# Stacks of four heads built by twelve two-part transfers instead of transfers and spreading products

## The edit

The four parts lie in one tile, and a transfer copies a query part and a key part of one head together, 32 rows of two times 576 values, into one block of both stacks: three transfers for a head, twelve in all, each of twice the bytes of one before. Each head has its own semaphore. The selection matrices, their products and the copies of their results are gone. The first three maxima of head 1 also use the high parts alone. Four narrow score steps of the first pair of heads stand among the wide ones in the lists. Nine filling products stand between the maxima where three stood. In the late stage the tiles A and D are exchanged.

```diff
-NATURAL = [(0, c) for c in QUERY_CHUNKS[0]]
-MOVED = (2, 3)
-PICKS = 2 * 6 + 1
+NATURAL = [(h, c) for h in (0, 1) for c in QUERY_CHUNKS[0]]
+MOVED = (0, 1, 2, 3)
+PARTS_OF = {"q lo": 0, "q hi": 1, "k lo": 2, "k hi": 3}
+STACK_ROWS = [("q hi", "k hi"), ("q lo", "k hi"), ("q hi", "k lo")]
+STACK_AT = [0, 2, 1]
...
-        ("max", 0, 1): 1, ("max", 0, 0): 2}
+        ("max", 0, 2): 2, ("max", 0, 0): 2, ("max", 0, 1): 2, ("max", 1, 2): 2, ("max", 0, 3): 1}
...
-FOUR_PE = """q A, k B, vT C, max 0 2 D, max 0 1 A, sq 1 B, sk 1 C, max 0 0 D, max 1 0 A, max 1 1 B, sk 0 C, max 1 2 D, sq 0
-A, max 1 4 B, max 1 3 C, row 0 0 D, max 0 3 A, max 2 0 B, st 0 0 4 D, max 3 1 C, max 3 2 A, st 0 0 2 B, max 2
-2 D, max 2 1 C, st 0 0 1 A, max 3 0 B, st 0 0 3 D, st 0 0 0 C, max 0 4 A, row 0 1 B, max 2 3 D, max 3 3 C, row
-1 0 A, st 0 1 2 B, max 3 4 D, st 0 1 3 A, max 2 4 C, st 0 1 1 B, st 0 1 0 D, st 0 1 4 A, pv 0 3 C, pv 0 1, pv
-0 2, den 0 2, den 0 1, den 0 0, pv 0 4, pv 0 0, st 1 0 3 A, st 1 0 2 D, st 1 0 0 B, st 1 0 4 C, row 1 1 A,
-proj 0 D, st 1 0 1 B, st 1 1 0 A, st 1 1 1 C, st 1 1 2 D, st 1 1 3 B, qka 0 A, st 1 1 4 C, pv 1 0 D, den 1 0,
-den 1 1, den 1 2, pv 1 4, pv 1 2, pv 1 1, pv 1 3, qkx 1 A, qka 1, proj 1 D
+FOUR_PE = """q A, k B, vT C, max 1 0 A, max 1 1 B, max 0 2 D, max 0 1 C, max 0 0 A, max 1 2 B, max 0 3 D, row 0 0 C, max 0
+4 A, max 1 3 B, max 1 4 D, st 0 0 1 C, st 0 0 0 A, max 2 0 B, max 2 1 C, row 1 0 D, max 2 2 A, st 0 0 2 B, max
+3 1 D, st 0 0 3 C, max 3 2 A, st 1 0 0 B, max 3 0 D, st 0 0 4 C, max 3 3 A, st 1 0 2 B, row 0 1 D, max 2 3 C,
+st 1 0 3 A, st 1 0 4 B, st 0 1 2 D, max 2 4 C, st 0 1 3 A, max 3 4 B, st 0 1 1 D, st 0 1 0 C, st 0 1 4 A, row
+1 1 B, pv 0 3 D, pv 0 2, den 0 1, den 0 2, den 0 0, pv 0 1, pv 0 4, pv 0 0, st 1 1 4 A, st 1 1 3 B, st 1 0 1
+C, proj 0 D, st 1 1 1 B, st 1 1 0 A, st 1 1 2 C, qka 0 D, den 1 2 A, den 1 0, pv 1 0, den 1 1, pv 1 3, pv 1 2,
+pv 1 4, pv 1 1, qkx 1 D, qka 1, proj 1 A
...
-q, k, vT, sq 1, sk 1, sk 0, sq 0, row 0 0, ex 0 0 4, ex 0 0 2, ex 0 0 1, ex 0 0 3, ex 0 0 0, row 0 1, row 1 0,
-ex 0 1 2, ex 0 1 3, ex 0 1 1, ex 0 1 0, ex 0 1 4, ex 1 0 3, ex 1 0 2, ex 1 0 0, row 1 1, ex 1 0 4, ex 1 0 1,
-ex 1 1 0, ex 1 1 1, ex 1 1 2, ex 1 1 3, qkh 0, ex 1 1 4, qkh 1
+q, k, vT, row 0 0, ex 0 0 1, ex 0 0 0, row 1 0, ex 0 0 2, ex 0 0 3, ex 1 0 0, ex 0 0 4, ex 1 0 2, row 0 1, ex
+1 0 3, ex 1 0 4, ex 0 1 2, ex 0 1 3, ex 0 1 1, ex 0 1 0, row 1 1, ex 0 1 4, ex 1 1 4, ex 1 1 3, ex 1 0 1, ex 1
+1 1, ex 1 1 0, ex 1 1 2, qkh 0, qkh 1
...
-low q, low k, max 0 2, max 0 1, max 0 0, max 1 0, max 1 1, max 1 2, max 1 4, max 1 3, max 0 3, max 2 0, max 3
-1, max 3 2, max 2 2, max 2 1, max 3 0, max 0 4, max 2 3, max 3 3, max 3 4, max 2 4, den 0, att 0, sum 1 0 1,
+low q, low k, max 1 0, max 1 1, max 0 2, max 0 1, max 0 0, max 1 2, max 0 3, max 0 4, max 1 3, max 1 4, max 2
+0, max 2 1, max 2 2, max 3 1, max 3 2, max 3 0, max 3 3, max 2 3, sum 1 0 1, max 2 4, max 3 4, den 0, att 0,
 sum2 0, sum 1 0 0, sum 1 1 0, sum 1 1 1, stack 0, den 1, att 1, sum2 1, stack 1
...
-sum 0 0 1, sum 0 0 0, sum 0 1 1, sum 0 1 0
+sum 0 0 0, sum 0 0 1, sum 0 1 1, sum 0 1 0
...
-        q_stack = sb("q_stack", [HEADS, N], F32R)
-        k_stack = sb("k_stack", [HEADS, N], F32R)
-        q_hi, k_hi, q_lo, k_lo = (sb(n, [N], F32R) for n in ("q_hi", "k_hi", "q_lo", "k_lo"))
+        stacks = sb("stacks", [2, HEADS, N], F32R)
+        q_stack, k_stack = (stacks[:, i] for i in range(2))
+        qk_parts = sb("qk_parts", [len(PARTS_OF), N], F32R)
+        q_hi, k_hi, q_lo, k_lo = (qk_parts[:, PARTS_OF[of]] for of in ("q hi", "k hi", "q lo", "k lo"))
         qk_bias = sb("qk_bias", [2])
-        picks = sb("picks", [PICKS, HD], F32R)
...
-            def stack_rows(stack, blocks, src):
-                for b in blocks:
-                    for h in MOVED:
-                        sp.dma_start(stack[b * HD:(b + 1) * HD, h, :].bitcast(F32),
-                                     src[h * HD:(h + 1) * HD, :].bitcast(F32)).then_inc(stacked, 16)
-
-            sp.wait_ge(hi_of["q"], 1)
-            stack_rows(q_stack, (0, 1), q_hi)
-            sp.wait_ge(hi_of["k"], 1)
-            stack_rows(k_stack, (0, 2), k_hi)
-            wait_drained(sp, ("q",))
-            stack_rows(q_stack, (2,), q_lo)
-            wait_drained(sp, ("k",))
-            stack_rows(k_stack, (1,), k_lo)
+            for h in MOVED:
+                for at, (q_part, k_part) in zip(STACK_AT, STACK_ROWS):
+                    first, second = PARTS_OF[q_part], PARTS_OF[k_part]
+                    sp.wait_ge(hi_of["q"], 1)
+                    sp.wait_ge(hi_of["k"], 1)
+                    if q_part == "q lo":
+                        wait_drained(sp, ("q",))
+                    if k_part == "k lo":
+                        wait_drained(sp, ("k",))
+                    src = qk_parts[h * HD:(h + 1) * HD, first:second + 1:second - first, :]
+                    sp.dma_start(stacks[at * HD:(at + 1) * HD, :, h, :].bitcast(F32), src.bitcast(F32))\
+                        .then_inc(stacked[h], 16)
...
-            act.wait_ge(picks_zero, 1)
-            for h in range(2):
-                eye = w("ident")[:, h * HD:(h + 1) * HD].unsqueeze(1)
-                s.activation(picks[:, 6 * h + 2:6 * h + 5:2, :], eye.broadcast_to([128, 2, HD]), ACT.Copy)\
-                    .then_inc(picks_ready, 1)
-                s.activation(picks[:, 6 * h + 5:6 * h + 6, :], eye, ACT.Copy).then_inc(picks_ready, 1)
...
-            def stack_copy(use, h):
-
-                t = wait_full(act, (use, h))
-                dst = {"sq": q_stack, "sk": k_stack}[use]
-                s.activation(dst[0:SH, h, :].rearrange("p (a n) -> p a n", a=2), t.ap[0:SH, :, 0:NH], ACT.Copy)\
-                    .then_inc(t.drained, 1)
...
-            def spread(use, h):
-
-                t = take(pe, (use, h))
-                pe.wait_ge(picks_ready, 4)
-                n = use[1]
-                pe.wait_ge(hi_of[n], 1)
-                wait_drained(pe, (n,))
-                high, low = {"q": (4, 0), "k": (2, 1)}[n]
-                columns = picks[:].rearrange("p b d -> p (b d)")[:, 6 * h * HD:]
-                for half in range(2):
-                    part = slice(half * NH, (half + 1) * NH)
-                    mm(t.ap[0:SH, half, 0:NH], columns[:, high * HD:][:, 0:SH], rounded[n][:, part], start=True, stop=False)
-                    ins = mm(t.ap[0:SH, half, 0:NH], columns[:, low * HD:][:, 0:SH], remainder[n][:, part],
-                             start=False, stop=True)
-                ins.then_inc(t.full, 1)
...
-                if h in MOVED:
-                    pe.wait_ge(stacked, 16 * STACK_COPIES)
-                else:
-                    wait_drained(pe, ("sq", h))
-                    wait_drained(pe, ("sk", h))
+                pe.wait_ge(stacked[h], 16 * len(STACK_ROWS))
```

More of the change, by code:

```diff
@@ L150 @@
 FOUR_POOL = """
-sum 0 0 1, sum 0 0 0, sum 0 1 1, sum 0 1 0
+sum 0 0 0, sum 0 0 1, sum 0 1 1, sum 0 1 0
 """
 LATE_PE = """
-values 2 0 B, values 2 1, scores 2 0 A, scores 2 3 C, scores 2 2 D, scores 2 1 B, scores 2 4 A, row 2 0 D,
-probs 2 0 2 D, probs 2 0 0 C, probs 2 0 1 B, row 2 1 A, sum 2 0 4 D, sum 2 0 0, sum 2 0 1, probs 2 1 0 A,
-sum 2 0 2, probs 2 1 1 C, sum 2 0 3, probs 2 1 2 A, sum 2 1 0, sum 2 1 2, sum 2 1 1, sum 2 1 3, sum 2 1 4,
+values 2 0 B, values 2 1, scores 2 0 D, scores 2 3 C, scores 2 2 A, scores 2 1 B, scores 2 4 D, row 2 0 A,
@@ L159 @@
+probs 2 0 2 A, probs 2 0 0 C, probs 2 0 1 B, row 2 1 D, sum 2 0 4 A, sum 2 0 0, sum 2 0 1, probs 2 1 0 D,
+sum 2 0 2, probs 2 1 1 C, sum 2 0 3, probs 2 1 2 D, sum 2 1 0, sum 2 1 2, sum 2 1 1, sum 2 1 3, sum 2 1 4,
 conv 0 hh 0 B, conv 0 hl 0, conv 0 hh 2, conv 1 lh 0, conv 0 lh 0, conv 0 hh 1, conv 0 lh 1, conv 0 hl 2,
 conv 1 hl 1, conv 1 hh 2, conv 0 hl 1, conv 0 lh 2, conv 1 hl 0, conv 1 hl 2, conv 1 hh 0, conv 1 lh 1,
-conv 1 lh 2, conv 1 hh 1, qk 3 0 D, qk 3 1 B, values 3 0 A, values 3 1, wino 0 2 hh D, scores 3 1 B,
@@ L162 @@
[L162 to L166, removed]
@@ L167 @@
-mix 1 A, mix 0, wino 1 1 hh, wino 1 1 lh, wino 1 2 hl, wino 1 0 hl, wino 1 1 hl, wino 2 2 lh, wino 2 2 hh, wino 2 1 lh,
+conv 1 lh 2, conv 1 hh 1, qk 3 0 A, qk 3 1 B, values 3 0 D, values 3 1, wino 0 2 hh A, scores 3 1 B,
+scores 3 0 C, scores 3 3 D, wino 0 1 lh, wino 0 2 lh, scores 3 2 B, wino 0 1 hl, wino 0 2 hl, wino 0 1 hh,
+wino 0 3 hh D, scores 3 4 C, wino 0 0 hl, wino 0 3 hl, row 3 0 B, wino 0 0 lh, wino 0 3 lh, probs 3 0 2 B,
+probs 3 0 1 A, wino 0 0 hh, probs 3 0 0 C, sum 3 0 4 B, row 3 1 A, sum 3 0 3, sum 3 0 1, probs 3 1 1 A,
@@ L168 @@
+probs 3 1 0 C, sum 3 0 0, sum 3 0 2, probs 3 1 2 A, ycT D, sum 3 1 2, sum 3 1 3, sum 3 1 0, sum 3 1 1, sum 3 1 4,
+gram D, wino 1 3 hh B, wino 1 3 lh, wino 1 2 hh A, wino 1 2 lh, wino 1 0 hh, PcT D, wino 1 0 lh, wino 1 3 hl,
+mix 1 D, mix 0, wino 1 1 hh, wino 1 1 lh, wino 1 2 hl, wino 1 0 hl, wino 1 1 hl, wino 2 2 lh, wino 2 2 hh, wino 2 1 lh,
```

(11 more changed lines are left out.)

## The computation

```python
h = _group_norm(x.reshape(B, C, N), norm_w, norm_b)
q = jnp.einsum('oc,bcn->bon', q_w, h) + q_b[None, :, None]
k = jnp.einsum('oc,bcn->bon', k_w, h) + k_b[None, :, None]
v = jnp.einsum('oc,bcn->bon', v_w, h) + v_b[None, :, None]
q = q.reshape(B, NUM_HEADS, Ch, N)      # 4 heads of 32 channels, N = 576
k = k.reshape(B, NUM_HEADS, Ch, N)
attn = jnp.einsum('bhcn,bhcm->bhnm', q, k) * (1.0 / np.sqrt(Ch))
attn = jax.nn.softmax(attn, axis=-1)
out = jnp.einsum('bhnm,bhcm->bhcn', attn, v).reshape(B, C, N)
out = jnp.einsum('oc,bcn->bon', p_w, out) + p_b[None, :, None]
return x + out.reshape(B, C, H, W)
```

## Baseline

| what | value |
|---|---|
| median of 3 runs | 111.19 us (111.02 to 111.61) |
| the profiled execution, its own time | 110.89 us |
| its span (core 0, the slowest) | 109.1 us |
| spans of the eight cores | 107.4 to 109.1 us |
| mean granted TensorE clock of core 0 | 0.979 |
| busy share PE, DVE, ACT, POOL | 91%, 58%, 52%, 53% |

### One profiled run, no edit

One profiled execution on the slowest core, in us unless ns is written; L12 is line 12 of the kernel. 1 busy time (PEld: TensorE's weight loads), 2 busy tenths in 40 slices (PEclk: granted clock), 3 DMA queues, 4 the chain that ended last, 5 costly groups with the idle time before them and its releaser, 6 DMA issues. The chain is left out here.

```text
span 109.1 us, 2018 instructions; the slowest of 8 cores (107.4 to 109.1 us)
## 1 busy us (share of the span) xinstructions
PE 99.0 (91%) x650; PEld 74.6 (68%) x650; DVE 63.2 (58%) x147; ACT 56.6 (52%) x132; POOL 58.1 (53%) x68
## 2 busy tenths in 40 slices
PE   6998999998599999999977899999879899999980
PEld 2585648665497732675753578997679778899980
DVE  5043562959598801668578308652775644977970
ACT  4048527347149870499359942044649685631310
POOL 8999248999203999705989999920000002503300
PEclk9999999999959999999999999999999999999998
DMA  2691900443292000000000000000000000000003
GB/s 58 186 309 41 377 25 0 110 113 72 50 331 93 0 6 0 0 0 6 0 3 0 0 0 0 6 0 0 0 0 0 0 6 0 0 0 3 0 6 108
DMA packets 2170, 5.21 MB, mean 48 GB/s; under 512 B 368, under 2 KB 1136, under 8 KB 2160
## 3 DMA queue, kind: packets, MB, share of 16 engines
q1 hardware_dynamic: 2016, 4.98, 14.4%
q10 hardware_dynamic: 144, 0.10, 0.5%
HBM read 3.90 MB, written 0.29 MB: 38 GB/s over the span
## 5 line engine op out<-in xcount | busy, mean ns | idle before, releaser
L533 POOL TENSOR_TENSOR probs<-late_pads 128x192 f32<-128x192 f32 (+2 forms) x6 | 4.1, 708 | 26.1 <-DVE late_pads L1067 21.5
L560 POOL TENSOR_TENSOR pair_sums<-probs 128x768 f32<-128x768 f32 x4 | 7.2, 1830 | 6.7 <-ACT probs L787 6.7
L863 ACT ACTIVATE q_stack<-probs 128x312 fp32r<-128x312 f32 (+2 forms) x10 | 3.8, 409 | 9.7 <-POOL probs L533 6.4
L1155 PE MATMUL ps_A<-ones 128*128 128x512 bf16 x22 | 7.1, 471 | 1.1 <-DVE minus_half L902 1.1
L1092 DVE TENSOR_TENSOR k_stack<-probs,q_stack 128x312 fp32r<-128x312 f32 (+2 forms) x12 | 5.3, 467 | 2.8 <-ACT q_stack L863 2.6
L671 POOL TENSOR_TENSOR wino_l<-conv_f,wino_h 128x384 fp32r<-128x384 f32 x6 | 6.3, 1051 | 0.6 <-issue 0.5
L787 ACT ACTIVATE probs<-ps_A 128x768 f32<-128x768 f32 (+2 forms) x5 | 3.4, 678 | 5.5 <-PE ps_A L1155 5.5
L1155 PE MATMUL ps_B<-k_stack,q_stack 128*128 128x288 f32 (+3 forms) x14 | 3.6, 344 | 2.8 <-DMA k_stack<-k_lo 1.8
L661 POOL TENSOR_TENSOR wino_h<-late_pads,conv_f 128x384 fp32r<-128x384 f32 x6 | 6.0, 1003 | 0.2
L662 POOL TENSOR_TENSOR late_pads<-late_pads,conv_f 128x384 f32<-128x384 f32 x6 | 6.0, 998 | 0.0
L610 POOL MEMSET k_stack<- 32x2304 f32 (+4 forms) x5 | 5.7, 1149 | 0.3
(11 more groups left out here) (293 smaller groups left out, 290.3 us busy)
## 6 DMA issues: line engine op xcount, KB each, us to landing
conv_f<-conv_w SPq DMA_DIRECT2D x4, 576.0 KB, 5.1
wts<-weights SPq DMA_DIRECT2D x1, 909.0 KB, 5.3
q_stack<-q_hi SPq DMA_DIRECT2D x4, 72.0 KB, 2.1
k_stack<-k_hi SPq DMA_DIRECT2D x4, 72.0 KB, 2.1
wts<-weights SPq DMA_DIRECT2D x1, 209.0 KB, 4.0
probs<-x SPq DMA_DIRECT2D x1, 180.0 KB, 3.5
out<-probs SPq DMA_DIRECT2D x1, 156.0 KB, 1.9
q_stack<-q_lo SPq DMA_DIRECT2D x2, 72.0 KB, 3.3
```

The source lines that it names most:

```text
L533: engine.tensor_tensor(input_rows(dst, n, part), a, b, op).then_inc(done[n][i], 1)
L560: engine.tensor_tensor(pair_sums[:, i, 2 * p:2 * p + 2, at:at + wide], first, second, ALU.add)\
L863: s.activation(input_rows(wino_in_h[n][i], n, part), input_rows(wino_in[n][:, i], n, part), ACT.Copy)\
L1155: return mm(ap, lhsT, rhs, start=True, stop=True)
```

## On the chip

New time over old: 1.0053, so slower.

The kernel took 111.89 us (median of 21 runs, 111.14 to 113.43), against 111.33 us before (21 runs on the same chips): 1.0053 times as long, 95% interval 1.0028 to 1.0078. A gain of 2.1 us was forecast, to 109.1 us; the change made the kernel slower by half a per cent. The ratios leave out runs in a slower state of the chip, with one die over 1% slower at a lower granted clock or a time over 1.5% above the fastest of the same kernel.

The account below looks back on a forecast made before the run. The prediction took waiting for the stacks, with VectorE idle twice, to bound the kernel around the change. Wide sums 1.2 us earlier plus 1.4 us less TensorE work minus 0.5 us of waiting gave 2.1 us: 109.1 us, range 107.8 to 110.5.

Parts of the forecast that it names:

- every stack before VectorE needs it: Stack transfers: heads complete near 23.2, 25, 27 and 29 us; six stack-free maxima occupy VectorE until 24.8, so later heads arrive first.
- the wide weighted sums 1.2 us earlier: Wide weighted sums, after the maxima and ScalarE's four early narrow exponentials: end near 43.3 us instead of 44.5, 1.2 us gained.
- a TensorE chain that starts earlier: Stages behind the attention stage: taken as a TensorE chain that begins earlier, so the 2.1 us gain is kept.
- from there to the narrow sums, with four narrow score steps done before: Narrow scores behind the wide sums: 1.4 us less TensorE work, about 0.5 us of it turning into waiting.
- twelve double-sized transfers would be issued every 0.61 us: Stack transfers: twelve double-sized issues were to keep the old pace of about 0.61 us each.
- both idle times: VectorE among the row maxima: idle 1.38 us before 23.11 and 1.32 us at 29.17; both, 2.7 us, were to go.
- The four narrow exponentials taken ahead: ScalarE before the wide weighted sums: four narrow exponentials of 0.49 us come first, so not all 2.7 us reaches the end.
- The narrow scores: Behind the wide sums: four of ten narrow score steps of about 0.35 us already done, 1.4 us less TensorE work.
- the 0.5 us: Behind the narrow scores: about 0.5 us of TensorE's saving turns into waiting for the normalised output and the projection.
- The forecast rival: Stacks: double transfers queue, heads land over 2 us late, TensorE's clock drops, about 112.3 us; slower by over 0.5%: 0.08.

## Looking back

### Why the prediction was wrong

**The main cause.** The kernel became 0.5% slower instead of 2% faster because two steps of the prediction failed. One expected every stack before VectorE needs it and the wide weighted sums 1.2 us earlier; on cores at full clock they came 1.1 us later. The other took everything behind the attention stage for a TensorE chain that starts earlier by what the stage wins; 1.8 us of ScalarE work had moved ahead of a step of that chain and delayed it by 1.2 us. The terms, measured from the end of the low keys on cores whose clock had not dropped:

| term | forecast | measured |
|---|---|---|
| start of the wide sums | 1.2 us earlier | 1.1 us later |
| from there to the narrow sums, with four narrow score steps done before | 0.9 us shorter | 1.4 us shorter |
| from there to the second normalised output | no change | 1.2 us longer |
| second normalised output | 2.1 us earlier | 0.9 us later |

The first miss is the larger, 2.3 us. (On the slowest core of each kernel the wide sums came only 0.2 us later, at 18.7 instead of 18.5 us, as the old kernel's slowest core had spent 3.4 us before them at the lower clock.) The second is the one that turned a small gain into a loss: with it repaired alone the second output comes 0.5 us earlier than in the old kernel.

**The rounding that moved.** This term was missing in the prediction. ScalarE starts 1.77 us of rounding convolution taps after its last exponential, and the new list has that exponential ahead of the high part of the next stage's queries and keys. The high part came 28.9 us behind the low keys instead of 27.8; VectorE, in order behind it, normalised the second output at 32.1 instead of 31.1. With the rounding alone put back behind the high part the output came 1.46 us earlier, 1.2 us of it from the rounding, and the median span of the cores at full clock fell from 108.3 to 107.2 us (107.5 in the old kernel). The ratio to the old kernel went from 1.0053 to 0.9959 (0.9912 to 1.0005), but that rests on five of twelve runs; the median of all twelve, 112.00 us, is no better than with the change as made. The old kernel with the high part moved behind the last exponential, so that the rounding precedes it, was 1.7% slower. The rows to see it were in the timeline before, where the rounding stands at 50.24, right behind the high part at 49.30.

**The stacks arrive late.** The prediction had each head's stack there before VectorE asks for it, at 25, 27 and 29 us for heads 1 to 3, because twelve double-sized transfers would be issued every 0.61 us. On the slowest core TensorE waited for these three until 27.25, 29.11 and 31.34. Counted from the low keys, the four stacks were complete 1.0 to 1.6 us later than estimated in the median of the eight cores. The issues, for all of that tile's transfers (duration in ns, min/median/max):

```profile
L586 SPq DMA_DIRECT2D stacks<-qk_parts x12: 585/585/1910, 19.4 to 28.4; - x12
```

They started every 0.69 us, not 0.61; the first could start only when both high parts were there, at 19.41, where the old kernel issued its first at 18.34; one issue took 1.9 us; and a transfer took 2.8 us to land, where the single-sized ones had taken 2.1. A long issue of 0.8 to 1.8 us had been there before the change too, on every core, and the prediction left it out. The double-sized transfers kept the DMA engines 0.90 busy at 202 to 214 GB/s, so that little was left to gain from issuing faster: with the issues shared between two engines the last stack was complete 0.8 us earlier, the first 1.1 us later, and the wide sums did not start earlier. That kernel was 3% slower, on cores whose clock had fallen.

The 202 to 214 GB/s agree with the Trainium skill, page "SBUF — State Buffer", section "Door 1: The DMA port swizzle": a range of 32 partitions reaches only 8 of the 16 ports, with an asymptote near 218 GB/s. The 243 GB/s with two issuers lie above that figure, and no run shows why. The page "DMA: Bandwidth & Descriptors" of the Trainium skill, section "Issuing engines are not separate DMA queues", says that DMAs of several engines run on the same 16 DMA engines, which the run with two issuers bears out: landing took 4.7 us instead of 2.8.

**The rest of the late start.** The stacks are not all of it. With four of the twelve transfers left out (one of the three partial products missing) and the rounding put back, no wait of TensorE for a stack was left, and the wide sums still started at 17.39 us from the low keys, 0.2 us later than in the old kernel, 0.9 us earlier than with the change as made and 0.7 us earlier than with the rounding alone put back. So 0.7 to 0.9 us of the 2.3 us are late stacks, and the other 1.4 us or more would have been missed with every stack in time. The rows show two things in this rest that the forecast, with 0.76 us for each maximum and both idle times gone, has no term for. The two fills between the first maxima spread them to 1.0 us, so that the first six end near 25.6 instead of 24.8 and VectorE loses 0.9 us in idle times of about 0.2 us. And VectorE's list now has a pair sum of 0.56 us, after 0.44 us of waiting for its exponential, ahead of its last two maxima. How much each of the two cost no run separates. The four narrow exponentials taken ahead, which the forecast counted, cost 0.6 us: with them put back the wide sums started that much earlier.

**The narrow scores: right, and undersized.** Forecast were 1.4 us less TensorE work and 0.5 us given back. From the start of the wide sums to the start of the narrow ones the kernel took 10.6 us before and 9.2 after, so the 0.5 us did not come back there; with the four narrow steps put back the change was 1.5% slower still.

**The fills and the clock.** With three fills instead of nine the first six maxima ended 1.25 us earlier, TensorE then waited up to 2.5 us for the stacks, all eight cores fell to the lower clock, and the kernel was 1.3% slower than the old one. The nine fills, which cost VectorE time, kept the clock up in this stretch. They did not do so everywhere: with nine fills and the rounding or the narrow steps put back, three of sixteen cores still fell to the lower clock near 30 us, behind waits of 1.4 to 2.1 us for a stack.

**The forecast rival** had every stack over 2 us late and TensorE fall to its lower clock, 112.3 us. On the slowest core the stacks were about 2.2 us late, in the median of the cores less. The fall did not happen there: near 30 us the clock stayed at 1.0 on all eight cores of the profiled execution, where the old kernel had four cores that dropped.

**Both steps repaired.** With the rounding moved and a third of the transfers left out the kernel took 109.2 us, ratio 0.978. That this is the time forecast is partly luck: cores at full clock gained 1.3 us, not 2.1, that kernel computes one partial product less, and the rest came from clocks that no longer fell on any core.

### What to carry to other kernels

When a list of steps is reordered, look for work that hangs on a position in it ("after the last exponential") and has no entry of its own; compare engine by engine what now stands ahead of each step that others wait for. Before counting on idle time to vanish, add up what the new list itself puts between the steps: here fills and a pair sum left VectorE no faster even when no transfer was awaited. Before counting on larger transfers, read the DMA share and the GB/s of that stretch at the present size: doubling the bytes took a share of about 0.5 to 0.90 and the landing from 2.1 to 2.8 us, and a second issuing engine then gained nothing. A wait that looks like idle time of one engine may also cost the TensorE clock behind it, so judge by the slowest core and by the cores at full clock separately.

### What the runs showed of the hardware

- Copies inside SBUF from 32 rows to 32 rows moved 115 GB/s at a DMA share of 0.48 with 72 KB each (the old kernel, 20 to 22 us), 202 to 214 GB/s at 0.90 with 144 KB, and 243 GB/s at 1.01 with two issuing engines. Time to landing grew with the load: 2.1, 2.8 and 4.7 us.
- In each burst of issues one (sometimes two) took 0.8 to 1.9 us where the others took 0.58, on all cores of the kernels before and after. In four of the six kernels of the experiments one to five cores had none. Its cause was not found.
- TensorE's granted clock fell in the old kernel on the four cores that had waited 1.59 to 1.84 us for a stack and not on the four that had waited 1.06 to 1.46 us. There is no sharp limit between them: with nine fills one core waited 1.70 us and kept its clock, and with three fills all eight fell, with waits of 1.06 to 2.48 us. At the lower clock a pair of products of 288 columns took 0.82 us instead of 0.50.
